# Own chunks and own degrees of the tail go from VectorE to GpSimd and ScalarE

## The edit

GpSimd compares the own chunks 5, 6 and 7 into `own_at`, and the first two own degree chunks in place, each with two compares with zero in one instruction. ScalarE counts these two degree chunks, after the third and the fourth high half of the probabilities. VectorE keeps the third own degree chunk, compare and count in one, behind a wait for ScalarE's two. The low halves 0 to 3 of the probabilities move up, to right behind the large softmax's shift.

```diff
--- before.py
+++ after.py
@@ -256,6 +256,7 @@
         counted = sem("counted")
         degree_edges = sem("degree_edges")
         own_ready = sem("own_ready")
+        own_degree_edges = sem("own_degree_edges")
         own_counted = sem("own_counted")
         sums_free = sem("sums_free")
         own_first_done = sem("own_first_done")
@@ -547,11 +548,34 @@
 
                     pool.wait_ge(masked, u + 1)
 
+                def present(to, item):
+
+                    return nc.gpsimd.tensor_scalar(to, item, 0.0, 0.0, ALU.is_equal, ALU.is_equal)
+
+                def own_edges(g):
+
+                    n, t = STREAM.index(("own", DG, g)), GT * (g % DG)
+                    pool.wait_ge(own_first_done, DG)
+                    pool.wait_ge(own_ready, g)
+                    pool.wait_ge(*loaded(n))
+                    present(own_at[:, t:t + GT, :], raw[:, n % RAW, :, 0:QW]).then_inc(own_ready, 1)
+
+                def own_degree(k):
+                    n = OWN_DEGREES[k]
+                    tiles = raw[:, n % RAW, 0:QT, :]
+                    pool.wait_ge(*loaded(n))
+                    present(tiles, tiles).then_inc(own_degree_edges, 1)
+
                 for r in range(DG - 1):
                     power(xmean, rstd, GT * r, GT * (r + 1), var_ready, GT * (r + 1), rstd_ready)
                 power(xmean, rstd, DT - GT, DT, var_ready, DT, rstd_ready)
+                own_edges(DG + 1)
                 keys_low(0)
                 keys_low(1)
+                own_edges(DG + 2)
+                own_edges(DG + 3)
+                own_degree(0)
+                own_degree(1)
                 power(xmean, rstd, DT, DT + QT, var_ready, DT + QT, rstd_ready)
                 keys_low(2)
                 keys_low(3)
@@ -963,6 +987,18 @@
                                                     accum_out=degp[:, GT * g + q, r:r + 1])
                     last.then_inc(counted, 1)
 
+                def count_own(k):
+                    n = OWN_DEGREES[k]
+                    _, r, g = STREAM[n]
+                    act.wait_ge(own_degree_edges, k + 1)
+                    act.wait_ge(counted, len(COUNTED))
+                    if k:
+                        act.wait_ge(own_counted, k)
+                    for q in range(QT):
+                        last = nc.scalar.activation(counted_edges[:, q, :], raw[:, n % RAW, q, :], ACT.Copy,
+                                                    accum_out=degp[:, GT * g + q, r:r + 1])
+                    last.then_inc(own_counted, 1)
+
                 def take_sums(r):
                     act.wait_ge(at_used, LAST[r] + 1)
                     for b in range(2):
@@ -1046,6 +1082,8 @@
                     if i >= PT:
                         act.wait_ge(pu_done, i - PT + 1)
                     hi(pT_hi[:, i % PT, :], ps[:, PT_BANK[i % PT], :], pT_ps, i + 1, pT_hi_ready)
+                    if i in (2, 3):
+                        count_own(i - 2)
                     if i in (1, 2):
                         for e in range(QT):
                             exp_inside(i + 1, e)
@@ -1167,9 +1205,11 @@
             with dve.If(flag == 0):
                 def degrees(n, kind, r, g):
 
+                    if kind == "own" and g > DG or n in OWN_DEGREES[:-1]:
+                        return
                     item = raw[:, n % RAW]
                     dve.wait_ge(*loaded(n))
-                    if kind == "own":
+                    if kind == "own" and g <= DG:
                         if g == DG:
                             dve.wait_ge(own_first_done, DG)
                         t = GT * (g % DG)
@@ -1179,7 +1219,8 @@
                             dve.wait_ge(own_ready, g + 1)
                         tiles = item[:, 0:len(counts_degree(g)), :]
                         ts(tiles, tiles, 0.0, None, ALU.not_equal).then_inc(degree_edges, 1)
-                    if n in OWN_DEGREES:
+                    if n == OWN_DEGREES[-1]:
+                        dve.wait_ge(own_counted, len(OWN_DEGREES) - 1)
                         for q in range(QT):
                             last = ts(item[:, q, :], item[:, q, :], 0.0, None, ALU.not_equal, ALU.add,
                                       accum_out=degp[:, GT * g + q, r:r + 1])
@@ -1394,17 +1435,14 @@
                         outside_large()
                     if item == ("own", DG, DG + 2):
                         softmax_large()
-                    if item == ("degree", DG + 2, DG):
-                        probs_lo(0)
-                        probs_lo(1)
+                        for i in range(PT):
+                            probs_lo(i)
                 dve.wait_ge(counted, len(COUNTED))
                 dve.wait_ge(own_counted, len(OWN_DEGREES))
                 invert_degrees(slice(DT, DT + QT))
                 dve.wait_ge(own_second_done, DG)
                 dve.wait_ge(late_loaded, 32)
                 residuals(range(DT, DT + QT), lambda t: ps[:, OWN_BANK, (t - DT) * F:(t - DT + 1) * F])
-                probs_lo(2)
-                probs_lo(3)
                 outside_small(0)
                 probs_lo(4)
                 normalise(range(DT, DT + QT), DG + 1, own_normed)
```

## The program it belongs to

```python
def _L0_gnn_ref(input_features, adj, W, b):
    A = (adj != 0).astype(input_features.dtype)
    hidden = input_features @ W + b
    deg = jnp.sum(A, axis=0)
    return A @ hidden / deg[:, None]

def _L1_gnn_ref(x, b, edge_encoding, ptr, Wq, bq, Wk, bk, Wv, bv):
    graph_id = jnp.searchsorted(ptr, jnp.arange(n), side='right') - 1
    mask = graph_id[:, None] == graph_id[None, :]
    query, key, value = x @ Wq.T + bq, x @ Wk.T + bk, x @ Wv.T + bv
    a = jnp.where(mask, query @ key.T * scale, 0.0)
    scores = (a + b + edge_encoding) * jnp.where(mask, 1.0, -1000000.0)
    softmax = jax.nn.softmax(scores, axis=-1) * mask
    return softmax @ value

x = _layernorm(x + _L0_gnn_ref(x, adj, W, b))
x = _layernorm(x + _L1_gnn_ref(x, adj, adj, ptr, Wq, bq, Wk, bk, Wv, bv))
```

## Where the time went without the edit

| | us |
|---|---|
| measured time, median of 3 (lowest, highest) | 270.21 (269.59, 270.99) |
| span of the profiled execution, slowest core | 265.0 |
| spans of the 8 cores | 256.5 to 265.0 |
| TensorE busy | 232.7 |
| VectorE busy | 163.0 |
| ScalarE busy | 146.9 |
| GpSimd busy | 53.2 |

### Its profile

One profiled execution on the slowest core, in us unless ns is written; L12 is line 12 of the kernel. 1 busy time (PEld: TensorE's weight loads), 2 busy tenths in 40 slices (PEclk: granted clock), 3 DMA queues, 4 the chain that ended last, 5 costly groups with the idle time before them and its releaser, 6 DMA issues.

```text
span 265.0 us, 4601 instructions; the slowest of 8 cores (256.5 to 265.0 us)
## 1 busy us (share of the span) xinstructions
PE 232.7 (88%) x1782; PEld 226.9 (86%) x1782; DVE 163.0 (62%) x287; ACT 146.9 (55%) x375; POOL 53.2 (20%) x58
## 2 busy tenths in 40 slices
PE   7399999999999999999399999988793996779980
PEld 7498999999999999999399998988793996679970
DVE  2359797335541671334448896577575965998754
ACT  2347628914996572498876458252621679258410
POOL 1039999100000000000003300003014300660011
PEclk9779999999979999999979999999998899999797
DMA  5999999999999979999999998999699559930001
GB/s 115 287 335 291 272 314 334 333 341 352 314 315 324 339 244 331 315 335 338 346 346 341 319 343 324 331 329 331 247 295 294 184 141 249 333 142 1 2 28 61
DMA packets 14878, 71.67 MB, mean 270 GB/s; under 512 B 1922, under 2 KB 5250, under 8 KB 7810
## 3 DMA queue, kind: packets, MB, share of 16 engines
q1 hardware_dynamic: 14850, 71.31, 82.5%
HBM read 70.78 MB, written 0.52 MB: 269 GB/s over the span
## 4 chain that ended last, share of the span: by engine, by line
PE 39%; DMA 24%; DVE 21%; ACT 9%; POOL 3%; issue 2%; SPq 1%; DVEq 0%; POOLq 0%; ACTq 0%
PE ps L638 19%; DMA raw<-in_adj_t 16%; PE ps L582 10%; ACT counted_edges L962 6%; DMA raw<-in_adj_own 5%; PE ps L654 3%; DVE least L1193 3%; DMA raw<-in_x_t 2%; DVE xk L1210 2%; PE ps L589 2%; DVE at L1132 2%; DVE xk L1230 2%; DVE raw L1181 2%; DVE xT_lo L1124 2%; DVE xstats L1213 2%
## 5 line engine op out<-in xcount | busy, mean ns | idle before, releaser
L638 PE MATMUL ps<-hid,at 128*128 128x256 f32 x1024 | 126.0, 285 | 7.9 <-DVE at L1132 7.7
L638 PEld LDWEIGHTS ps<-hid,at 128*128 128x128 f32 x1024 | 124.7, 194 | 8.9 <-issue 4.7
L1132 DVE TENSOR_SCALAR at<-raw 128x2048 fp32r<-128x2048 f32 x32 | 40.9, 1277 | 41.8 <-DMA raw<-in_adj_t 32.6
L962 ACT ACTIVATE counted_edges<-raw 128x512 uint8<-128x512 f32 x66 | 40.8, 620 | 28.4 <-DVE raw L1181 28.0
L962 ACT ACTIVATE counted_edges<-at 128x512 uint8<-128x512 f32 x72 | 44.6, 621 | 19.9 <-DVE at L1132 19.1
L524 POOL TENSOR_TENSOR rstd<-xmean,consts 128x4 f32<-128x4 f32 (+1 forms) x5 | 3.7, 733 | 161.3 <-DVE xmean L1216 161.3
L487 POOL TENSOR_TENSOR hid<-hsum,hid 128x512 fp32r<-128x512 f32 x16 | 29.6, 1886 | 16.0 <-ACT hid L930 16.0
L1181 DVE TENSOR_SCALAR raw<-raw 128x2048 f32<-128x2048 f32 (+1 forms) x17 | 20.3, 1192 | 12.6 <-DMA raw<-in_adj_t 12.4
L654 PE MATMUL ps<-hid,own_at 128*128 128x256 f32 x128 | 18.8, 313 | 4.2 <-DVE own_at L1176 4.2
L654 PEld LDWEIGHTS ps<-hid,own_at 128*128 128x128 f32 x128 | 18.2, 220 | 4.4 <-DVE own_at L1176 4.4
L582 PE MATMUL ps<-w_hi,xT_hi 128*128 128x256 f32 x64 | 14.5, 310 | 4.8 <-DVE xT_lo L1124 4.7
(11 more groups left out here) (178 smaller groups left out, 304.5 us busy)
## 6 DMA issues: line engine op xcount, KB each, us to landing
raw<-in_adj_t SPq DMA_DIRECT2D x49, 1024.0 KB, 10.4
raw<-in_adj_own SPq DMA_DIRECT2D x6, 1024.0 KB, 12.6
raw<-in_x_t SPq DMA_DIRECT2D x8, 512.0 KB, 10.2
raw<-in_adj_t SPq DMA_DIRECT2D x6, 512.0 KB, 8.7
xk<-in_x SPq DMA_DIRECT2D x4, 512.0 KB, 6.6
sc<-in_adj_own SPq DMA_DIRECT2D x4, 512.0 KB, 9.9
out<-y SPq DMA_DIRECT2D x2, 256.0 KB, 2.7
w_in<-in_W SPq DMA_DIRECT2D x1, 256.0 KB, 3.1
```

The lines of the kernel that those rows point to most:

```text
L638: last = nc.tensor.matmul(ps[:, bank + t // 2, (t % 2) * F:(t % 2 + 1) * F], at[:, k % AT, q, t * P:(t + 1) * P], hid[:, GT * g + q, half ...
L962: last = nc.scalar.activation(counted_edges[:, q, :], edges[:, q, :], ACT.Copy, accum_out=degp[:, GT * g + q, r:r + 1])
L1132: ts(at[:, k % AT], raw[:, n % RAW], 0.0, None, ALU.not_equal).then_inc(at_ready, 1)
```

## Timing with the edit

The edit cost 3.2% of the run time.

The changed kernel takes 279.09 us (median of 4 runs), the kernel before 270.42 us beside it: a ratio of 1.0315, 95% interval 1.0273 to 1.0357. It is 8.7 us slower, where 2.2 were forecast, and outside the range. Measured a second time, with the experiments, it took 276.38 us against 268.38 us, a ratio of 1.028 (1.021 to 1.035).

The account below looks back on a forecast made before the run. The small group's path through the last own degree count to the normalised own rows was taken to set the end: 270.2 + 2.0 (count's wait for ScalarE) + 0.2 (TensorE's clock) = 272.4 us, range 270.0 to 275.0.

Parts of the forecast that it names:

- What sets the end: Small group's path: last own degree chunk, count, residual, normalised own rows; TensorE waits for those, what follows moves as a block.
- ScalarE's counts, priced at 1.24 us each, and the last count's wait for them, 2.0 us: ScalarE's second own count ends at 225.97; VectorE's last count then ends at 227.28 against 225.30, 2.0 us later.
- GpSimd's first own compare, taken to be as long as the 1.69 us that VectorE's took beside GpSimd, so worth zero: First own compare, moved from VectorE to GpSimd: about the same length as VectorE's slowed 1.69 us, so zero.
- The second and third own compares: Among three 128x1024 compares removed from VectorE, where most of the removal bought nothing; no length on GpSimd, no term.
- The second path: ScalarE's queue: high half before the second count ends at 223.49 as before; only two counts of 1.24 us added.
- TensorE's clock, 0.2 us for a chance: TensorE idles longer ahead of the own rows; 16 products took 3.30 us after idling, 2.07 before: 0.2 us added.
- The way out, VectorE's normalise slipping in between GpSimd's two key subtractions: Not-slower case: normalise gets between GpSimd's key subtractions, gives back about 2.1 us, 270.3 us; chance within 0.5% 0.29.

## Afterwards

### Why the prediction was wrong

**The main cause.** The change tied the count of the own degree chunks closely to the large rows' probabilities and at the same time made those probabilities late. Before, VectorE counted the own degree chunks as their transfers landed; only two low halves of the probabilities stood ahead of the last count, and they had slack. The change puts two counts into ScalarE's queue behind the third and fourth high halves, and VectorE's last count behind ScalarE's and behind four low halves. The own compares on GpSimd, 3.63 us each against 0.69 us on VectorE (the first of them 1.7 to 2.6 us on six of the eight cores, where GpSimd worked beside it), make the probabilities late, as TensorE transposes them only after the product of the last own chunk.

The statistics of the own rows then came 32.2 to 32.3 us after own chunk 5's compare began, against 25.8 before (means of eight cores). Of these 6.4 to 6.5 us, 2.9 to 3.0 lie ahead of the first transpose of the probabilities (20.5 to 20.6 against 17.6) and 3.5 behind it (11.7 against 8.3). The 11.7 us were the same on every core and in each kernel with the counts on ScalarE, so no slack was left there.

Two runs took the change apart. With the own compares alone on GpSimd the transposes were just as late, and the kernel took 269.84 us, 0.3% over the kernel before (interval -0.1 to 0.7%). With the own compares back on VectorE and the counts left on ScalarE it took 271.90 us, 1.1% over. Both together took 2.8% in the second measurement, 276.38 us, and 3.2% in the first. In the mean span of the cores this is 1.4, 4.4 and 7.1 us: the closer tie is the larger part, and the delay of the compares, which slack took up in part when it stood alone, came on top nearly in full. Another 1.6 us of the loss lies outside the cores' spans, only where GpSimd had all five compares; its cause is open.

**Step by step.**

- *What sets the end.* The prediction said that the own rows' path through the last degree count sets it, that TensorE waits for those rows before its small transposes, and that the rest moves as a block. That was right: TensorE's small transposes began at 243.96, right after the normalise, and the part behind it stayed between 30.5 and 31.4 us.
- *ScalarE's counts, priced at 1.24 us each, and the last count's wait for them, 2.0 us.* Right in mechanism, and in the length of the counts: they took 1.23 and 1.25 us in the chain. With them left out, the changed kernel took 274.33 us in place of 276.38. The wait was under-sized for the chip as a whole. The forecast read core 2 alone, where the statistics came 9.5 us after the first transpose before, and 2.0 more is 11.5, close to the 11.7 measured. The mean core stood at 8.3, and with the own compares back on VectorE its statistics came 3.6 us later than before; that kernel's time was 2.9 us over (1.1%, interval 0.4 to 1.8%).
- *GpSimd's first own compare, taken to be as long as the 1.69 us that VectorE's took beside GpSimd, so worth zero.* This is the step that failed, with the next one. No row gave the length of a compare of 128x1024 on GpSimd, and the 1.69 us was VectorE's length while GpSimd worked beside it; its next two took 0.69 us. On GpSimd the length was 3.63 to 3.84 us. Where the counts stayed on ScalarE, moving the three own compares back to VectorE took the kernel from 276.38 to 271.90 us: a term put at zero was worth 4.5 us.
- *The second and third own compares were left out of the sum altogether.* They ran back to back for 7.40 us behind a key subtraction, and TensorE's transposes of the probabilities wait for the last of them by its order. The prediction named them as taken off VectorE and gave them no price on GpSimd. With one greater-than-zero compare in GpSimd's instruction in place of two equalities, each took 2.79 us in place of 3.63, which brought the transposes forward by 2.7 us and the kernel to 273.89 us.
- *The second path.* The prediction dated the high halves from the trace before and added only the counts. It tied the degree count to ScalarE's queue, and did not ask what else could make that queue late.
- *TensorE's clock, 0.2 us for a chance.* Mis-sized. The granted clock was 0.50 after both longer waits. The 16 own products took 3.78 us, where they took 3.30 before, and the 24 weighted products behind the small transposes, for which the prediction had no term, took 4.79 us in place of 2.86. With unused products in the two waits the 16 took 2.18 us and the 24 again 2.87, and the kernel took 274.03 us, some 2.3 us less than the changed kernel. Part of that gain was open in the kernel before too, and it overlaps with the other shares.
- *The way out, VectorE's normalise slipping in between GpSimd's two key subtractions.* It half happened. VectorE began at 240.78, before the second subtraction did at 241.27. The first of its two normalises ended 0.15 us after the first subtraction, in between the two. The second, begun at 241.41, took 2.50 us and ended 0.16 us after the second subtraction. TensorE needs both, so from the statistics to the end of the normalise it was 5.9 us in place of 6.3: 0.4 us came back, not 2.1.

**What stays open.** From own chunk 5's compare to the span's end the mean core took 6.6 to 7.0 us longer, less than the 8.0 and 8.7 us measured. The rest lies outside the spans. In every execution of the kernel before, and of the two kernels with one part of the change, the measured time was 1.75 to 1.93 us over the slowest core's span. In every execution of the changed kernel, and of the three variants that keep all five compares on GpSimd, it was 3.22 to 3.60 us over. What takes these 1.6 us was not looked for. Own chunk 5's compare also began 1.0 to 3.4 us later in every kernel profiled after the one before. That is mostly scatter: the mean span grew by 7.1 us over all executions of the second measurement, and the part behind that compare by 6.6 us in its profiled one.

### What to carry to other kernels

Before work goes to an engine that looks idle, ask what stands ahead of it in that engine's order: work queued behind another path's steps inherits that path's delays, and slack that hides one delay is gone once a second has used it. Here one part cost 0.3%, the other 1.1%, and both 2.8%. An engine's length for an operation has to come from a row of that engine with that form; another engine's length while the two collide says nothing. Here the wait that the slower engine made for TensorE was paid again in the clock of what followed: 24 products took 4.79 us in place of 2.86.

### What the runs showed of the hardware

- GpSimd's compare of 128x1024 f32 with two operations in one instruction takes 3.63 us, with one operation 2.79 us, while its subtraction of two such tensors takes 2.42 us. So one input is not cheaper than two here. The shorter one also compares in another way (greater than zero, not equality), so the 0.84 us between them is not shown to be the price of an operation. The Trainium skill, "GPSIMD Engine Reference", section 4.1 Engine selection, has one-input work on GpSimd at roughly line rate; here VectorE's compare of the same shape, with one operation, took 0.69 us, a quarter of GpSimd's 2.79, and the measurement decides.
- VectorE's normalise of 128x256, four in 1.38 us when GpSimd is idle, took 3.13 us for two while GpSimd ran two subtractions back to back. One normalise ended 0.15 us after the first subtraction, the other 0.16 us after the second. The Trainium skill, "GPSIMD Engine Reference", section 8 Key points, says that GpSimd shares its SBUF interfaces with VectorE. The trace agrees, and shows that one of VectorE's instructions got in between two back-to-back ones of GpSimd, and the next waited through the whole second one.
- TensorE's granted clock was 0.66 over the 6 us from 203 us, in which it did nothing, and 0.50 over the next 6 us of work; with that wait mostly filled it stayed at 1.00.
